# Two row halves of the TensorE array for the transform of the Gram stage, even and odd channels of a chunk in different PSUM banks

## The diff under test

Each matmul of the transform now uses 64 rows of the array: the even channel's pixels (rows 0 to 63) or the odd channel's (rows 64 to 127), with the 64 x 64 block of the transform. The two channels of a pair go to two different PSUM banks, so that a bank holds the 8 even or the 8 odd channels of a chunk. TensorE works on both banks of a chunk together; the evictions write every other channel of `high` and `low`; ScalarE waits until both banks of a chunk are done; GpSimd takes a chunk (16 channels) at a time.

```diff
--- before.py
+++ after.py
@@ -48,6 +48,14 @@
 B_BANKS = CB // CHB
 BANK_ORDER = [*range(BANKS - B_BANKS, BANKS), *range(BANKS - B_BANKS)]
 CHUNK_ORDER = [b // 2 for b in BANK_ORDER[::2]]
+B_CHUNKS = CB // CHC
+
+
+def channels(b):
+
+    chunk, a = divmod(BANK_ORDER[b], 2)
+    return slice(CHC * chunk + a, CHC * (chunk + 1), 2)
+
 
 G1_PARTS = [(0, 4), (4, 8), (8, 12), (12, GROUPS_K)]
 QT_AHEAD = 3
@@ -319,20 +327,19 @@
                 take_root(0)
                 for t in range(TILES):
                     for b in range(BANKS):
-                        act.wait_ge(dft_ready, t * BANKS + b + 1)
+                        act.wait_ge(dft_ready, t * BANKS + 2 * (b // 2) + 2)
                         if b == 0 and t:
 
                             act.wait_ge(gram_ready, t * ENTRIES)
                             if t <= OWN:
                                 act.wait_ge(stored, 16 * t)
-                        first = CHB * BANK_ORDER[b]
                         if t == 0 and b < UNSCALED:
                             act.wait_ge(fwd_scaled, 1)
                             factor = tscale[:, 0, 0:1]
                         else:
                             factor = 1.0 if b < B_BANKS else 0.5
-                        act.activation(high[:, 1:, first:first + CHB],
-                                       psD[b % 4].rearrange("p (q a s) -> p s (q a)", a=2, s=SLOTS)[:, 1:, :],
+                        act.activation(high[:, 1:, channels(b)],
+                                       psD[b % 4].rearrange("p (q s) -> p s q", s=SLOTS)[:, 1:, :],
                                        ACT.Copy, scale=factor).then_inc(high_ready, 1)
                         if t + 1 < TILES:
                             if t == 0 and b % 3 and 2 * (b // 3) + b % 3 - 1 < CHUNKS:
@@ -364,11 +371,10 @@
                 pool.memset(sums1, 0.0).then_inc(diag_summed, 1)
 
                 for t in range(TILES):
-                    for b in range(B_BANKS):
-                        pool.wait_ge(high_ready, t * BANKS + b + 1)
-                        cols = slice(CHB * b, CHB * (b + 1))
-                        pool.tensor_scalar(half_b[:, 1:, cols], high[:, 1:, CA + CHB * b:CA + CHB * (b + 1)], 0.5, None,
-                                           ALU.mult).then_inc(half_ready, 1)
+                    for c in range(B_CHUNKS):
+                        pool.wait_ge(high_ready, t * BANKS + 2 * c + 2)
+                        pool.tensor_scalar(half_b[:, 1:, CHC * c:CHC * c + CHC],
+                                           high[:, 1:, CA + CHC * c:CA + CHC * c + CHC], 0.5, None, ALU.mult).then_inc(half_ready, 1)
                     pool.wait_ge(dc_high, t + 1)
                     pool.tensor_scalar(half_b[:, 0, :], high[:, 0, CA:CH], 0.5, None, ALU.mult).then_inc(half_ready, 1)
 
@@ -387,16 +393,22 @@
                 def transform(t, banks):
 
                     for b in banks:
+                        if b % 2:
+                            continue
                         i, n = t * CHUNKS + b // 2, t * BANKS + b
                         if b == (0 if t else UNSCALED):
                             pe.wait_ge(fwd_scaled, t + 1)
                         pe.wait_ge(x_in[i % XRING], 16 * (i // XRING) + 16)
                         if n >= 4:
-                            pe.wait_ge(low_ready, n - 3)
-                        for q in range(4):
-                            mm = pe.matmul(psD[b % 4][:, P * q:P * (q + 1)], xring[:, i % XRING, 4 * (b % 2) + q, :],
-                                           fwd_sb[:] if n < UNSCALED else fwd_scale[:, t % 2, :], start=True, stop=True)
-                        mm.then_inc(dft_ready, 1)
+                            pe.wait_ge(low_ready, n - 2)
+                        basis = fwd_sb[:] if n < UNSCALED else fwd_scale[:, t % 2, :]
+                        for q in range(CPAIRS):
+                            for a in range(2):
+                                rows = slice(SLOTS * a, SLOTS * a + SLOTS)
+                                mm = pe.matmul(psD[(b + a) % 4][:, SLOTS * q:SLOTS * (q + 1)], xring[rows, i % XRING, q, :],
+                                               basis[rows, rows], start=True, stop=True)
+                                if q == CPAIRS - 1:
+                                    mm.then_inc(dft_ready, 1)
                 pe.wait_ge(fwd_in, 16)
                 transform(0, range(UNSCALED))
                 sum_squares(0)
@@ -417,7 +429,7 @@
                                            start=True, stop=True)
                         mm.then_inc(shift_sum, 1)
                         pe.wait_ge(dc_ready, 1)
-                    pe.wait_ge(half_ready, t * (B_BANKS + 1) + B_BANKS)
+                    pe.wait_ge(half_ready, t * (B_CHUNKS + 1) + B_CHUNKS)
                     for n, g in enumerate(ENTRY_ORDER):
                         e = t * ENTRIES + n
                         to = psG[e % 4]
@@ -433,7 +445,7 @@
                             continue
                         if g == 0:
                             pe.wait_ge(dc_low, t + 1)
-                            pe.wait_ge(half_ready, (t + 1) * (B_BANKS + 1))
+                            pe.wait_ge(half_ready, (t + 1) * (B_CHUNKS + 1))
 
 
                         for i in range(2):
@@ -511,12 +523,12 @@
                     _, neg, inverse, unscale = (tscale[:, t, j:j + 1] for j in range(4))
                     for b in range(BANKS):
                         dve.wait_ge(high_ready, t * BANKS + b + 1)
-                        cols = slice(CHB * BANK_ORDER[b], CHB * (BANK_ORDER[b] + 1))
-                        v = psD[b % 4].rearrange("p (q a s) -> p s (q a)", a=2, s=SLOTS)
+                        cols = channels(b)
+                        v = psD[b % 4].rearrange("p (q s) -> p s q", s=SLOTS)
 
                         copies = [cols]
                         if t == 0 and b < B_BANKS:
-                            copies.append(slice(cols.start + CB, cols.stop + CB))
+                            copies.append(slice(cols.start + CB, cols.stop + CB, 2))
                         if t == 0 and b < UNSCALED:
                             for dst in copies:
                                 dve.tensor_scalar(dc_raw[:, dst], v[:, 0, :], tscale[:, 0, 0:1], None, ALU.mult)
```

## The program it belongs to

```python
x = x + conv(gn(x), w0, filter0)
x = x + conv(gn(x), w1, filter1)
# gn: group norm, 32 groups of 6 channels, over the image
# conv: 1x1 mixing of the 192 channels, then on each 8x8 patch
#       rfft2, a product with filter[channel, 8, 5], irfft2
def _L0_conv_ref(x, w_proj, fft_filter):
    y = jnp.einsum('oc,bchw->bohw', w_proj, x)
    ...
    f = jnp.fft.rfft2(yp.astype(jnp.float32))
    f = f * fft_filter
    yp = jnp.fft.irfft2(f, s=(P, P))
```

## Where the time went without the edit

| | before |
|---|---|
| runs, median (lowest to highest) | 766.46 us (763.97 to 775.6) |
| profiled execution: its own time, span of its slowest core | 770.28 us, 768.3 us |
| spans of the 8 cores | 751.8 to 768.3 us |
| PE, DVE, ACT, POOL busy | 612.6, 465.1, 365.1, 120.7 us |
| granted TensorE clock, 20 to 40 us / 250 to 360 us | 0.62 / 1.00 |

### Profiler output for the unedited kernel

One profiled execution on the slowest core, in us unless ns is written; L12 is line 12 of the kernel. 1 busy time (PEld: TensorE's weight loads), 2 busy tenths in 40 slices (PEclk: granted clock), 3 DMA queues, 4 the chain that ended last, 5 costly groups with the idle time before them and its releaser, 6 DMA issues. The chain is left out here.

```text
span 768.3 us, 15089 instructions; the slowest of 8 cores (751.8 to 768.3 us)
## 1 busy us (share of the span) xinstructions
PE 612.6 (80%) x6261; PEld 547.6 (71%) x6261; DVE 465.1 (61%) x960; ACT 365.1 (48%) x674; POOL 120.7 (16%) x101
## 2 busy tenths in 40 slices
PE   3388497895987989999965775886996798699673
PEld 3388497895987989999954663775993495496541
DVE  0366385883765868788888868753486048138160
ACT  4884372762736757543307301333443544545544
POOL 0410410603205050504370002000000000000000
PEclk9599799897997999999985787898887588689888
DMA  8979599695895646251416334005999679673507
GB/s 260 343 249 344 177 317 286 183 362 152 258 331 172 192 135 196 84 104 52 157 38 128 93 92 124 0 1 108 212 175 243 250 145 235 278 140 135 220 27 302
DMA packets 127335, 140.28 MB, mean 183 GB/s; under 512 B 101844, under 2 KB 107428, under 8 KB 126372
## 3 DMA queue, kind: packets, MB, share of 16 engines
q1 hardware_dynamic: 126178, 137.67, 61.8%
q10 hardware_dynamic: 1090, 1.65, 0.8%
HBM read 63.78 MB, written 50.36 MB: 149 GB/s over the span
## 5 line engine op out<-in xcount | busy, mean ns | idle before, releaser
L397 PE MATMUL ps<-region,big 128*128 128x128 f32 x1504 | 185.6, 286 | 42.1 <-DVE high_low L528 38.4
L397 PEld LDWEIGHTS ps<-region,big 128*128 128x128 f32 x1504 | 181.1, 202 | 44.5 <-issue 44.0
L1045 DVE STREAM_TRANSPOSE big<-big 128x1024 f32<-128x1024 f32 x48 | 102.3, 2238 | 117.3 <-ACT big L729 117.3
L334 ACT ACTIVATE high_low<-ps 128x504 f16<-128x504 f32 x188 | 107.2, 597 | 127.4 <-DMA kept<-high_low 62.6
L838 PE MATMUL ps<-region,high_low 128*128 128x192 f16 x1280 | 129.4, 275 | 15.1 <-ACT wts L740 15.1
L838 PEld LDWEIGHTS ps<-region,high_low 128*128 128x128 f16 x1280 | 126.8, 110 | 20.2 <-issue 19.3
L528 DVE SCALAR_TENSOR_TENSOR high_low<-high_low,ps 128x504 f16<-128x504 f16 x188 | 125.3, 669 | 0.0
L370 POOL TENSOR_SCALAR region<-high_low 128x504 f16<-128x504 f16 x64 | 92.0, 1467 | 173.0 <-ACT high_low L334 173.0
L443 PE MATMUL ps<-high_low 128*128 128x192 f16 x512 | 106.6, 246 | 3.8 <-DVE high_low L528 1.5
L312 ACT ACTIVATE region<-big 128x1024 f16<-128x1024 f32 x96 | 101.5, 1058 | 15.6 <-DMA big<-x_gram 15.0
L445 PE MATMUL ps<-high_low 128*128 128x192 f16 x512 | 106.6, 247 | 0.0
(11 more groups left out here) (175 smaller groups left out, 600.3 us busy)
## 6 DMA issues: line engine op xcount, KB each, us to landing
big<-x_gram SPq DMA_DIRECT2D x96, 512.0 KB, 5.5
kept<-high_low SPq DMA_DIRECT2D x4, 6144.0 KB, 23.4
out<-big SPq DMA_DIRECT2D x24, 512.0 KB, 3.6
out<-wts SPq DMA_DIRECT2D x24, 512.0 KB, 3.9
big<-by_frequency SPq DMA_DIRECT2D x1, 3840.0 KB, 16.2
big<-filter_rows SPq DMA_DIRECT2D x3, 768.0 KB, 5.0
big<-by_frequency SPq DMA_DIRECT2D x2, 960.0 KB, 10.2
big<-filter_rows SPq DMA_DIRECT2D x1, 1536.0 KB, 7.9
```

The source lines that it names most:

```text
L334: act.activation(high[:, 1:, first:first + CHB], psD[b % 4].rearrange("p (q a s) -> p s (q a)", a=2, s=SLOTS)[:, 1:, :], ACT.Copy, scale=f ...
L397: mm = pe.matmul(psD[b % 4][:, P * q:P * (q + 1)], xring[:, i % XRING, 4 * (b % 2) + q, :], fwd_sb[:] if n < UNSCALED else fwd_scale[:, t ...
L1045: dve.transpose(v, v).then_inc(turned, 1)
```

## Measured

The edit cost 18.2% of the run time.

The kernel became slower: 904.9 us (median of 4 runs, 899.31 to 908.76) against 771.03 us before (median of 4 runs beside it), 134 us more. Two of those four, 775.6 and 797.16 us, were slow runs, as this kernel has them now and then with the cores of a die at a lower clock, so the ratio goes by the fast ones, 763.97 and 766.46 us: 1.182, with a 95% interval of 1.170 to 1.194, or some 140 us. The profiled execution took 899.31 us; its slowest core's span is 897.4 us. The Gram stage ends near 524 us, before near 399 us, so nearly all of the difference lies in it: the rest takes 373 us after and 369 us before.

The account below looks back on a forecast made before the run. TensorE was taken to bound the transform, then other engines: at most about 3 us saved a tile, 24 us for eight, half largely lost in the first four, some 12 us net, hence 754 us, range 730 to 790.

Parts of the forecast that it names:

- TensorE bounds the transform before the change: Gram stage transform before the change: 22.3 us of TensorE matmuls a tile, against 19.2 us on ScalarE and 16.1 on VectorE.
- The halves side by side cost 0.93 us a chunk: Transform matmuls: row halves running side by side cut a chunk from 1.86 to about 0.93 us; the estimate was 1.2 to 1.5.
- A load of 64 x 128 costs some 55 ns: Transform weight loads: twice the columns of the store stage's 28 ns loads, so some 55 ns each.
- the pessimistic case: Transform weight loads: 32 loads a chunk take 1.8 us, less with overlap.
- The clock may be lower after idle time: Start of the Gram products: TensorE idles more in the transform, so the granted clock may be lower; no separate price.
- a milder form of the slow case: Whole kernel: the clock at half after idle stretches gives 785 us; no chance of its own.
- TensorE waits for two free banks at once: Transform: a new cost, as TensorE waits for two free banks and idles more; no size given.
- the 12 us net: Whole kernel: the gain expected from 8 tiles, some 12 us net, hence 754 us.
- The strided fp16 writes cost nothing: Evictions of the transform: strided writes add nothing, as both evictions take one element at a time either way.
- The other side: Transform: 64 x 128 loads serialize near 100 ns, 3.2 us a chunk, about 890 us; slower by over 2% had chance 0.25.

## Looking back

### Why the prediction was wrong

The main cause of the slowdown is that TensorE's transform fell to 1.2 GHz. The new matmuls of the two row halves bring no gain at full clock, and they run nearly all of the time at half. With the streamed columns of each half doubled by zeros, all else as in the change, the clock over a transform was 0.75 to 1.00, not 0.52 to 0.64, and the kernel took 808.15 us, not 904.9: 97 us less, or 12.3 of the 18.2 points in the ratio to before. The transforms agree: eight that take 28.7 us and not 40.5 would be 94 us. The second cause is that TensorE and ScalarE now wait for two banks together: put into the kernel before alone (with GpSimd by chunks), these waits cost 4.5%. With the evictions' strided writes added it is 6.2%. The transforms of core 0, from the first to the last start of a matmul in the trace, by tile (6th and 7th of eight):

| kernel | us, tile 6 | us, tile 7 | ratio of the whole kernel to before |
|---|---|---|---|
| before | 24.8 | 22.9 | 1 |
| the change | 40.5 | 40.5 | 1.182 |
| the change, 128 streamed columns a half | 28.7 | 28.7 | 1.059 |
| its banks, waits and evictions, matmuls of before | 28.7 | 28.7 | 1.062 |
| its waits alone | 27.6 | 27.6 | 1.045 |
| its evictions' writes alone | 23.7 | 23.5 | 1.005 |

The steps of the prediction, one by one:

- **TensorE bounds the transform before the change (22.3 us of matmuls a tile, VectorE and ScalarE below it).** Right: the last full transforms took 22.9 us and more, with few waits.
- **The halves side by side cost 0.93 us a chunk, 1.2 to 1.5 us with what the loads add.** This step failed: a chunk cost 1.79 us at full clock, as before the change, and 3.4 us at half. The halves do run side by side: the records of the two start mostly 7 to 40 ns apart and last 272 ns or more. But the step took for granted that half as many rows and streamed columns make a record shorter. From start to start a record took 112 ns at full clock with 128 rows and 128 streamed columns, with 64 rows and 64, with 64 rows and 128, and with 128 rows and 64, always with 128 stationary columns; with 64 stationary and 64 streamed columns it took 58 ns. The stationary columns set the time, and the change left them at 128: 16 records one after another became 16 pairs side by side, each as long as one record was.
- **A load of 64 x 128 costs some 55 ns, twice the 28 ns of a 32 x 64 load in the stage that transforms back; 32 of them, 1.8 us a chunk, are the pessimistic case.** The figure came out (56 ns a record, 1.79 us a chunk at full clock), but by luck. The 28 ns were the busy time of that group (21.2 us) divided by 768 loads; one load took 146 ns (median) there, up to 14 began within a quarter of a microsecond, in different parts of the array, and then the loads paused. Such a quotient is already a rate with all overlap in it, so nothing was left to take off for overlap; the forecast went below it, to 1.2 to 1.5 us, and all of the forecast gain came from that.
- **The clock may be lower after idle time, as the products begin.** It stood in the sum at no price of its own, and at 785 us as a milder form of the slow case. The clock did fall, but in the transform itself: in one that began at 346.6 us it stood at 0.50 from 352 to 388 us, and on through the first 4 us of the Gram products. Idle time alone doesn't explain it: TensorE idled 1.4 us in the 6 us before it fell and not at all after, while with 128 streamed columns a half it idled 5.5 of 29 us at a clock of 1.00. This is the term that cost most, the 97 us above.
- **TensorE waits for two free banks at once.** Named, but with no price in the sum: 24 us saved, less the half that lies in the first four tiles, is already the 12 us net. Alone it took the kernel from 772.61 to 809.74 us. With four banks for two chunks, the matmuls of a chunk, its two evictions and one of ScalarE's squares of a chunk between them form a cycle that no engine fills: 2.3 us a chunk, where TensorE's matmuls need 1.79.
- **The strided fp16 writes cost nothing.** ScalarE's eviction went from 591 to about 735 ns and VectorE's from 669 to 708, but alone that cost only 0.5%, as neither bounds the transform while banks are freed one by one.
- **The other side, serialized loads of near 100 ns and 3.2 us a chunk, at 890 us.** Its time was near by luck, as its mechanism was wrong. A chunk took 3.4 us and its records are 107 ns apart on average, but as pairs every 213 ns at half clock; what looks like a queue of loads is the clock.

The Trainium skill, "TensorE: Matmul & The Clock Gate", section "LDWEIGHTS (loading the stationary operand)", says that a load's time goes with the columns and not with the contraction rows. The trace agrees: a record takes 112 ns for 64 and for 128 rows, and 58 ns with half the stationary columns. By its figure, columns over 1.2, a load of 128 columns is an estimated 107 ns; the time of an fp32 record measured here is 112 ns at full and 213 ns at half clock, so for this case the measurement decides. The Trainium skill, "TensorEngine Tiling (Array Packing)", section "Key Properties", says that tiles of the array operate independently and can load and multiply in parallel. The pairs of records that start 7 to 75 ns apart agree.

What stays open is why the clock fell. It was at half for most of every transform of the change, on all eight cores, and at full in the late ones with 128 streamed columns, with the same loads, rows and waits. With 64 streamed columns on all 128 rows each core ran three or four transforms at half clock and the others at full, and with 64 stationary columns the late transforms had 0.80 to 1.00, so the number of streamed columns alone doesn't decide it. The halving of the clock itself is measured; no run was made to find its condition. It is also not shown how long the streaming of 128 columns alone would take, only that it fits into the 112 ns.

### What to carry to other kernels

Before a matmul is split over row parts of the array, find out whether its stationary or its streamed columns set the time of a record. Where the stationary ones do, as here, halving rows and streamed columns gives two records of the old length side by side, and no gain: the stationary columns have to shrink. A busy time divided by a count already holds all overlap, so nothing more may be taken off it. And look at the granted clock in a first profile of any such change: an engine without idle time can still stand at half clock. Whoever couples two buffers into one step should count the cycle over all engines, not only each engine's busy time.

### What the runs showed of the hardware

- From start to start, fp32 matmul records on the same rows of the array are 112 ns apart at full and 213 ns at half clock with 128 stationary columns, with 64 or 128 rows and with 64 or 128 streamed columns. With 64 stationary columns (64 rows, 64 streamed columns) it is 58 and 107 ns.
- Useless work can pay: 64 streamed columns of zeros more for nearly every matmul made the changed kernel 97 us faster, as the granted clock over a transform was 0.75 to 1.00, not 0.52 to 0.64.
- A write to every other fp16 channel slowed ScalarE's eviction of 504 elements per partition by about a quarter (591 to 735 ns), and VectorE's, which also reads every other channel, by 6% (669 to 708 ns).
- The clock row of a profile can be wrong at its start. The page after gives full clock in the first slices, but the matmuls in 55 to 59 us last 417 ns, as those at half clock do, not 272:

```profile
L408 PE MATMUL ps<-region,big x40: 417/417/472, 54.6 to 58.9; 64*128 64x64 f32 x40
```
